# Writing the feed-forward's quantised input as int8 and casting it on two engines

**Profile.** The page is one execution under the profiler, slowest core; times in us unless marked ns, Lnnn a source line. Parts: engine busy times, 40 slices in busy tenths (PEclk is TensorE's granted clock), DMA queues, the critical chain, the costliest instruction groups (busy, mean ns, idle before and its releaser), DMA issues. The chain is left out here.

```text
span 670.0 us, 14374 instructions
## 1 busy us (share of the span) xinstructions
PE 606.3 (90%) x4549; PEld 370.6 (55%) x4549; DVE 535.6 (80%) x996; ACT 389.0 (58%) x738; POOL 441.6 (66%) x540
## 2 busy tenths in 40 slices
PE   5276899999999999999999999999998996898797
PEld 3153646566767666666666576766564543333244
DVE  2867487888888797979888888879877846799886
ACT  1541456554656556555656565655545664999693
POOL 6224467786888878787869687887776683566100
PEclk9669799999999999999999999999999999999999
DMA  8408254535526272635354452717062400000024
GB/s 239 127 25 196 91 100 125 129 120 103 156 68 171 56 184 71 149 103 117 126 94 151 101 152 68 179 42 187 25 166 99 93 2 0 2 0 1 0 95 157
DMA packets 95479, 68.23 MB, mean 102 GB/s; under 512 B 5073, under 2 KB 95185, under 8 KB 95441
## 3 DMA queue, kind: packets, MB, share of 16 engines
q1 hardware_dynamic: 95440, 67.75, 38.6%
HBM read 38.11 MB, written 29.36 MB: 101 GB/s over the span
## 5 line engine op out<-in xcount | busy, mean ns | idle before, releaser
L1561 DVE TENSOR_REDUCE nm<-rg 128x2 f32<-128x512 f32 x256 | 164.9, 683 | 20.3 <-PE rg L503 18.7
L1199 ACT ACTIVATE pr<-ex 128x512 f32<-128x512 f32 x256 | 138.5, 593 | 72.0 <-PE ex L503 69.4
L1975 POOL TENSOR_TENSOR pair<-pr 128x1024 f32<-128x1024 f32 x64 | 151.0, 2359 | 7.6 <-ACT pr L1199 7.4
L503 PE MATMUL rg<-kst,qst 96*128 96x256 bf16 x512 | 92.2, 277 | 7.9 <-DVE nm L1561 5.6
L503 PE MATMUL ex<-qst,kst 98*128 98x256 bf16 x512 | 78.7, 273 | 1.2 <-ACT pr L1199 0.6
L503 PE MATMUL osum<-pr,vs 128*32 128x256 f32 x1024 | 75.3, 388 | 1.6 <-DVE tt L1589 1.6
L503 PEld LDWEIGHTS rg<-kst,qst 96*128 96x128 bf16 x512 | 37.6, 97 | 62.0 <-DVE nm L1561 41.0
L503 PE MATMUL gen<-ewt,ekv 128*128 128x256 f32 x256 | 63.3, 392 | 0.1
L503 PEld LDWEIGHTS ex<-qst,kst 98*128 98x128 bf16 x512 | 44.9, 97 | 25.3 <-issue 11.1
L1601 DVE RECIPROCAL yw<-yw 128x256 f32<-128x256 f32 x32 | 56.1, 1753 | 1.1
L2000 POOL TENSOR_TENSOR spl<-rest,spl 128x512 bf16<-128x512 f32 x32 | 37.1, 1159 | 27.4 <-ACT spl L1262 27.0
(11 more groups left out here) (166 smaller groups left out, 1237.7 us busy)
## 6 DMA issues: line engine op xcount, KB each, us to landing
split_scratch<-spl SPq DMA_DIRECT2D x32, 384.0 KB, 2.9
qst<-split_scratch SPq DMA_DIRECT2D x32, 384.0 KB, 5.6
kst<-split_scratch SPq DMA_DIRECT2D x32, 384.0 KB, 6.8
split_scratch<-spl SPq DMA_DIRECT2D x32, 256.0 KB, 2.8
xts<-in_xt SPq DMA_DIRECT2D x16, 256.0 KB, 2.8
xns<-in_xn SPq DMA_DIRECT2D x16, 256.0 KB, 3.1
split_scratch<-spl SPq DMA_DIRECT2D x32, 128.0 KB, 2.1
out_h<-x2t SPq DMA_DIRECT2D x7, 512.0 KB, 2.9
```

The costliest lines, as they stand in the source:

```text
L503: return nc.tensor.matmul(o, a, b, start=start, stop=stop)
L1199: nc.scalar.activation(pr[:, u % 4, 2 * half:2 * half + 2, :], ex[:, half, :], ACT.Exp, scale=float(FH) ** -0.5).then_inc(S["exp_done"], 1)
L1561: nc.vector.tensor_reduce(nm[:, b[1] % 2, j // 4 % 2, c:c + 2], rg[:, n % 2, :].rearrange("p (s k) -> p s k", s=2), AX.X, ALU.max, negate= ...
L1975: nc.gpsimd.tensor_tensor(ps2[:, m % 2], pr[:, 2 * m % 4], pr[:, 2 * m % 4 + 1], ALU.add).then_inc(S["pair_ready"], 1)
```

**Timings so far.**

| what | value |
| --- | --- |
| median of 3 runs | 671.93 us (670.13 to 674.78) |
| the profiled execution | 671.86 us, span 670.0 us |
| busy over the whole span | PE 90%, DVE 80%, POOL 66%, ACT 58% |
| second pass: ScalarE's first operation | starts at 627.13 us |
| 641.7 to 657.8 us (16.10 us), busy | PE 15.99, DVE 15.34, ACT 15.23, POOL 0.00 us |

**Computes.**

```python
def _act_fake_quant(x, clip_factor):
    scale = jax.nn.sigmoid(clip_factor) * jnp.max(jnp.abs(x)) / QMAX
    return jnp.clip(_ste_round(x / scale), -QMAX - 1.0, QMAX) * scale
...
xq = _act_fake_quant(x, clip_x[0])
gate = jnp.einsum('bsh,ih->bsi', xq, _weight_fake_quant(w_gate))
up = jnp.einsum('bsh,ih->bsi', xq, _weight_fake_quant(w_up))
h = _act_fake_quant(jax.nn.silu(gate) * up, clip_down[0])
return jnp.einsum('bsi,hi->bsh', h, _weight_fake_quant(w_down))
```

**Change tried.** ScalarE writes `hid` times the inverse scale to a new int8 buffer `hi` (two slots of a chunk); the rounding constant and both clamps fall away for all but the first two tiles of chunk 0. VectorE casts tiles 0 and 1 of a chunk from `hi` to `hq`, GpSimd tiles 2 to 5; for chunk 0 GpSimd casts each of these as it comes. ScalarE now does all six tiles of chunk 1, where it did four. TensorE waits for both casts; ScalarE waits for both before it writes a slot again.

```diff
+            hi = sb("hi", [P, 2, NI, CH], I8)
...
+                    for t in range(2, NI):
+                        pool.wait_ge(F["tile_magic"], t - 1)
+                        nc.gpsimd.tensor_copy(hq[:, 0, t], hi[:, 0, t]).then_inc(F["pool_cast"], 1)
+                    for c in range(1, NC):
+                        if c == 1:
+                            pool.wait_ge(F["tile_magic"], NI)
+                        else:
+                            pool.wait_ge(F["rest_magic"], c - 1)
+                            pool.wait_ge(F["down_done"], c - 1)
+                        nc.gpsimd.tensor_copy(hq[:, c % 2, 2:NI], hi[:, c % 2, 2:NI]).then_inc(F["pool_cast"], 1)
...
-                    def hid_magic(v, s):
-                        nc.scalar.activation(v, v, ACT.Identity, bias=magic[:], scale=inv[:, 1:2]).then_inc(s, 1)
+                    def hid_integers(c, a, z, s):
+                        nc.scalar.activation(hi[:, c % 2, a:z], hid[:, a:z, cols(c)], ACT.Copy, scale=inv[:, 1:2]
+                                             ).then_inc(s, 1)
...
                     for t in range(2, NI):
-                        hid_magic(hid[:, t, cols(0)], F["tile_magic"])
-                    hid_magic(hid[:, 2:NI, cols(1)], F["tile_magic"])
-                    hid_magic(hid[:, :, cols(2)], F["rest_magic"])
+                        hid_integers(0, t, t + 1, F["tile_magic"])
+                    for a, z in PARTS:
+                        hid_integers(1, a, z, F["tile_magic"])
+                    act.wait_ge(F["pool_cast"], NI - 2)
+                    hid_integers(2, 0, NI, F["rest_magic"])
                     act.wait_ge(F["scale_ready"], 2)
                     for c in range(NC - 1):
                         scale_down(c)
                         if c + 3 < NC:
-                            hid_magic(hid[:, :, cols(c + 3)], F["rest_magic"])
+                            act.wait_ge(F["pool_cast"], NI - 1 + c)
+                            if c == 0:
+                                act.wait_ge(F["tile_ready"], 3)
+                            else:
+                                act.wait_ge(F["hq_ready"], c)
+                            hid_integers(c + 3, 0, NI, F["rest_magic"])
...
-                    for t in range(NI):
+                    for t in range(2):
                         hid_tile(t)
...
-                    def hid_quantise(c):
+                    def hid_cast(c):
 
                         ve.wait_ge(F["down_done"], c - 1)
                         ve.wait_ge(F["rest_magic"], c - 1)
-                        nc.vector.tensor_scalar(hq[:, c % 2], hid[:, :, cols(c)], MAGIC - QMAX - 1.0, MAGIC,
-                                                ALU.max, ALU.subtract).then_inc(F["first_clamp"], 1)
-                        ve.wait_ge(F["first_clamp"], c - 1)
-                        nc.vector.tensor_scalar(hq[:, c % 2], hq[:, c % 2], QMAX, None, ALU.min).then_inc(F["hq_ready"], 1)
+                        nc.vector.tensor_copy(hq[:, c % 2, 0:2], hi[:, c % 2, 0:2]).then_inc(F["hq_ready"], 1)
...
-                    for n in range(len(PARTS)):
-                        hid_part(n)
+                    ve.wait_ge(F["tile_magic"], NI - 1)
+                    nc.vector.tensor_copy(hq[:, 1, 0:2], hi[:, 1, 0:2]).then_inc(F["tile_ready"], 1)
                     for c in range(NC):
                         if c + 2 < NC:
-                            hid_quantise(c + 2)
+                            hid_cast(c + 2)
                         finish(c)
...
                         if h == 0:
                             pe.wait_ge(F["hq_ready"], c - 1)
+                            pe.wait_ge(F["pool_cast"], NI - 2 + c)
```

More of the change, by code:

```diff
@@ L253, in build @@
             x_magic x_floor xq_ready gate_done up_done silu_done ups_ready even_ready odd_ready hid_max chain
-            tile_magic tile_floor tile_ready rest_magic first_clamp hq_ready down_done scaled down_turned out_ready""".split()}
+            tile_magic tile_floor tile_ready rest_magic pool_cast hq_ready down_done scaled down_turned out_ready""".split()}
         def stand(eng):
@@ L2364, in hid_tile @@
                         v = hid[:, t, cols(0)]
[L2365 to L2368, removed]
+                        shifted(v)
                         clamped(v, hq[:, 0, t], t + 1)
[L2371 to L2379, removed]
                     ve.wait_ge(F["inverse_ready"], 2)
-                    for t in range(NI):
+                    for t in range(2):
                         hid_tile(t)
                     nc.vector.tensor_scalar(sda[:], swd[:], scl[:, 1:2], None, ALU.mult).then_inc(F["scale_ready"], 1)
-                    def hid_quantise(c):
+                    def hid_cast(c):
                         ve.wait_ge(F["down_done"], c - 1)
                         ve.wait_ge(F["rest_magic"], c - 1)
-                        nc.vector.tensor_scalar(hq[:, c % 2], hid[:, :, cols(c)], MAGIC - QMAX - 1.0, MAGIC,
-                                                ALU.max, ALU.subtract).then_inc(F["first_clamp"], 1)
-                        ve.wait_ge(F["first_clamp"], c - 1)
-                        nc.vector.tensor_scalar(hq[:, c % 2], hq[:, c % 2], QMAX, None, ALU.min).then_inc(F["hq_ready"], 1)
+                        nc.vector.tensor_copy(hq[:, c % 2, 0:2], hi[:, c % 2, 0:2]).then_inc(F["hq_ready"], 1)
                     def finish(c):
@@ L2456, in down_tiles @@
                             r = ROWS[t]
-                            if c == 0:
+                            if c == 0 and t < 2:
                                 pe.wait_ge(F["tile_ready"], t + 1)
-                            elif t in (0, 2):
-                                pe.wait_ge(F["tile_ready"], NI + t // 2 + 1)
+                            elif c == 0:
+                                pe.wait_ge(F["pool_cast"], t - 1)
+                            elif t == 0:
+                                pe.wait_ge(F["tile_ready"], 3)
+                            elif t == 2:
+                                pe.wait_ge(F["pool_cast"], NI - 1)
                             for k in range(NK):
```

**Predicted.** TensorE, at about 4.0 us a chunk with ScalarE as full, was taken to bound the second pass; about -0.8 us at the head, perhaps another half from the slow stretch, nothing in the loop: 671.0 us, range 668.5 to 677.0.

**After the run.** The kernel needs nearly the same time, 0.49% less.

| | median us | runs | lowest to highest |
| --- | --- | --- | --- |
| before | 674.50 | 12 | 670.13 to 676.68 |
| with the change | 671.31 | 12 | 668.95 to 672.96 |

The ratio is 0.9951 with a 95% interval of 0.9933 to 0.9969: the kernel is faster by 2 to 4.5 us, 3.2 by the medians. The median of 671.93 us shown for the kernel before came from three runs; with twelve it is 674.50.

What follows compares the result with a forecast made beforehand.

Steps and rivals of the forecast that it cites:

- the clock: Head of the second pass: TensorE's slow stretch, eight matmuls in 3.32 us, would shorten, perhaps gaining another half microsecond.
- the hand-over: Head of the second pass: GpSimd's cast for chunk 1 ends at 635.4, 0.75 us before TensorE's row at 636.15.
- the loop: Second pass's chunk loop: TensorE is full at about 4.0 us a chunk, so removing VectorE's two clamps buys nothing.
- the slow stretch: Head of the second pass: TensorE's eight matmuls in 3.32 us; shortening them perhaps gains another half microsecond.
- The rival: Second pass: GpSimd casts at the two-input rate, 4.7 us a chunk, and paces it: about 678 us; slower by over 1%: 0.12.

**Why the prediction was right in its direction and too small.**

The main cause: at the head of the second pass the new kernel hands chunks 1 and 2 to TensorE sooner, because VectorE, which worked there for 9.0 us without a break before chunk 1 was complete, now casts once where it clamped twice, and only part of the tiles; and TensorE's pauses there no longer ended in three microseconds at half clock, in either traced execution. With the loop's part the second pass (from ScalarE's first operation to the last residual addition) fell from 40.26 to 37.19 us. The 3.07 us are made up of 1.32 (the clock), 1.08 (the hand-over) and 0.67 (the loop, from chunk 2's start to the end).

- Forecast: about 0.8 us less by an earlier hand-over of chunk 1's second part, "perhaps another half" from the slow stretch, 671.0 us in all. Measured: 671.31 us, but against 674.50 before rather than 671.93: 3.2 us less, a ratio of 0.9951 (0.9933 to 0.9969). The closeness of 671.0 to 671.31 is largely luck, the low median of the first three runs of before; the forecast gain of 0.9 us was under a third of the measured one.
- The clock was the term most undersized. Before, TensorE paused 1.38 and 0.83 us with four matmuls between, the granted clock fell from 1.00 to 0.50, and the next eight matmuls took 3.32 us; with idle matmuls in these pauses and nothing else changed they took 2.00 us, and the pass 38.94 instead of 40.26 us. The Trainium skill ("TensorE: Matmul & The Clock Gate", What's actually happening) says that a hardware block sets TensorE's clock, half or full, by how busy the engine has been. These two traces agree: 0.50 behind the pauses, 1.00 with them filled. The gain of this part is not certain in every execution: the new head with the old loop behind it met a fall too, which was then mostly hidden. The eight slow matmuls stood in the forecast, 0.41 us each against 0.26 later, but they were priced at about half a microsecond; 8 x 0.16 would have given 1.3.
- The hand-over was right in kind and undersized. GpSimd's cast of 2048 elements was put at 2.3 us and took 1.89; ScalarE was to be done 6.0 us into the pass, and GpSimd's cast, which waits for that, began after 5.55. So chunk 1's second part came 1.52 us sooner, not 0.75. But that is not what then paces the head: chunk 2 does, 10.80 us in, after ScalarE's seven operations (8.25 us) and a VectorE cast of 2.41 us. With the pauses merely filled chunk 2 started 11.88 us in; with chunks 0 and 1 alone changed 11.35, behind two clamps. The hand-over is thus worth 0.53 and 0.55 us, 1.08 in all. The run with chunks 0 and 1 alone met a fall of the clock that cost an estimated 0.11 us; without it the shares are 0.64 for the first two chunks and 0.44 for casting chunk 2.
- The step that failed outright: that TensorE runs the loop with hardly a gap, so that taking VectorE's clamps out buys nothing there. It waited 0.2 us for a clamp at every second chunk, which the rows of TensorE's timeline do not print as idle time; the chain of waits shows it, as a clamp that ends 0.05 us before a chunk's first matmul. Chunks followed after 4.14 and 3.94 us in turn and now follow after 3.93: from chunk 2 to the end 27.06 us became 26.39. The forecast had 4.0 us from durations and no wait, and so put this term at nothing where it was 0.67 us.
- The rival, GpSimd at its two-input rate of 2.3 ns an element and 678 us, fell: a cast took 0.92 ns an element. (Its sum was a little off: seven casts of 4.7 us from 633.1 us end at 666.0, not 666.7, which makes about 677 us.) But GpSimd is not the source of the gain either. With all casts given to VectorE the pass took 36.75 us, 0.44 less than with the change, and the kernel 0.9927 (0.9899 to 0.9956) of the time before.

**What to carry to other kernels.**

A row whose instructions take longer than the same ones elsewhere is a cost of its own: look for what the engine did before it, here pauses of about a microsecond each, and price it in full. Where three engines are each busy for about 4.0 us of a 4.05 us period, durations don't tell whether one still makes the other wait; the steps from chunk to chunk and the chain do. Before dividing work between VectorE and GpSimd, time it on VectorE alone: work laid side by side may only be done in turn.

**What the runs showed of the hardware.**

VectorE's cast of 1024 elements from int8 to bf16 took 0.68 us with GpSimd idle and 2.40 us when it began 0.04 us after a GpSimd cast of 1.89 us; a bf16 clamp of 2048 elements took 0.69 us alone and 2.26 us when it began during such a cast. In both the VectorE instruction ended 0.55 us after GpSimd's, a little less than it takes alone, so it waited rather than ran slower. The Trainium skill ("SBUF — State Buffer", Who interferes with whom) says that VectorE in its two-port modes and GpSimd share one pair of ports, which the first to start holds for its whole instruction while the other is blocked; this trace agrees: VectorE's cast ended 0.55 us after GpSimd's. It went the other way too: a GpSimd cast that began 0.5 us before the end of a VectorE clamp took 2.25 us instead of 1.89. VectorE's first clamps at the head were slowed too (0.83, 0.71 and 0.58 us beside GpSimd's casts, 0.48, 0.43 and 0.29 without). This cost the pass no time of its own, as ScalarE ended later, but it made one of TensorE's pauses 1.51 us, where it was 0.58 with all casts on VectorE.

The clock's fall to 0.50 came after pauses of 1.38 and 0.83 us in the kernel before (two of two executions) and, in one of three executions, after 0.71 and 1.51 us in the changed head. With the first pair filled by idle matmuls it stayed at 1.00 (one execution). Why the same pauses brought a fall in one execution and not in two others is left open.
